# A Perceiver block on one core: split f16 second products in the first experts, one row of steps for two groups of heads, a later division in thresholded attention

**Trace summary.** The page is one execution under the profiler, slowest core; times in us unless marked ns, Lnnn a source line. Parts: engine busy times, 40 slices in busy tenths (PEclk is TensorE's granted clock), DMA queues, the critical chain, the costliest instruction groups (busy, mean ns, idle before and its releaser), DMA issues.

```text
span 1470.9 us, 37205 instructions
## 1 busy us (share of the span) xinstructions
PE 1362.7 (93%) x15348; PEld 900.3 (61%) x15348; DVE 1031.2 (70%) x1504; ACT 1105.8 (75%) x1637; POOL 109.6 (7%) x150
## 2 busy tenths in 40 slices
PE   5888887999999898999999979999999999999969
PEld 2444443677776695333333357777777777777758
DVE  6999999000001405999999988888888888888842
ACT  3777876899996335888888868888887888888810
POOL 6323211000000005000000000000000000000000
PEclk7999999999999899999999999999999999999979
DMA  4454435676765383556655567777777677899630
GB/s 141 143 190 173 157 140 157 187 177 148 178 151 169 107 278 125 188 188 222 224 186 189 189 135 135 145 144 152 152 151 151 123 139 145 174 201 185 164 124 5
DMA packets 128846, 236.51 MB, mean 161 GB/s; under 512 B 9293, under 2 KB 114215, under 8 KB 128679
## 3 DMA queue, kind: packets, MB, share of 16 engines
q1 hardware_dynamic: 128678, 234.13, 60.1%
HBM read 155.98 MB, written 78.12 MB: 159 GB/s over the span
## 4 chain that ended last, share of the span: by engine, by line
PE 79%; DVE 11%; issue 5%; ACT 3%; DMA 1%; SPq 1%; POOL 0%; POOLq 0%; DVEq 0%; ACTq 0%
PE ps L754 78%; DVE small L1479 4%; DVE W L1413 3%; DMA W<-in_ctx_dram 1%; DVE p L1413 1%; ACT W L1231 1%; DVE W L1443 1%; ACT p L1246 0%; DVE q_all L1413 0%; DVE ctxT_b L1465 0%; ACT ps L1208 0%; ACT p L1208 0%; DVE att L1413 0%; PE ps L1072 0%; DVE ctxT_a_lo L1469 0%
## 5 line engine op out<-in xcount | busy, mean ns | idle before, releaser
L1413 DVE TENSOR_TENSOR p<-ps,p 128x512 f16<-128x512 f32 (+1 forms) x467 | 350.9, 752 | 62.0 <-ACT ps L1208 59.7
L1208 ACT ACTIVATE p<-ps 128x512 f16<-128x512 f32 (+1 forms) x490 | 329.2, 682 | 79.2 <-PE ps L754 76.8
L754 PEld LDWEIGHTS ps<-q_all,W 128*128 128x128 f16 (+1 forms) x3544 | 228.7, 99 | 66.2 <-issue 11.5
L754 PE MATMUL ps<-q_all,W 128*128 128x128 f16 (+2 forms) x3544 | 262.3, 226 | 4.4 <-DVE p L1413 2.4
L1208 ACT ACTIVATE ps<-ps 128x512 f32<-128x512 f32 x392 | 235.8, 602 | 0.0
L754 PE MATMUL ps<-v,p 128*128 128x130 f16 x3136 | 168.9, 206 | 8.4 <-DVE p L1413 4.6
L754 PE MATMUL ps<-wv,ctxT_a_hi 128*128 128x512 f16 (+1 forms) x588 | 155.1, 345 | 9.7 <-DVE W L1443 5.9
L754 PEld LDWEIGHTS ps<-v,p 128*128 128x128 f16 x3136 | 146.8, 97 | 15.3 <-ACT ps L1208 6.0
L1413 DVE TENSOR_TENSOR v<-ps,v 128x512 f16<-128x512 f32 x196 | 135.5, 692 | 16.2 <-ACT v L1304 3.8
L1580 DVE COPY att<-ps 128x512 f32<-128x512 f32 x1 | 0.7, 692 | 205.2 <-PE ps L754 205.2
L754 PE MATMUL ps<-wv,ctxT_b 128*128 128x512 f16 (+1 forms) x504 | 136.6, 339 | 0.0
(11 more groups left out here) (246 smaller groups left out, 1853.5 us busy)
## 6 DMA issues: line engine op xcount, KB each, us to landing
W<-keys_hi SPq DMA_DIRECT2D x54, 896.0 KB, 8.0
W<-keys_low SPq DMA_DIRECT2D x27, 896.0 KB, 11.8
keys_hi<-p SPq DMA_DIRECT2D x75, 224.0 KB, 1.9
keys_low<-p SPq DMA_DIRECT2D x75, 224.0 KB, 1.9
keys_hi<-W SPq DMA_DIRECT2D x65, 224.0 KB, 1.9
keys_low<-W SPq DMA_DIRECT2D x65, 224.0 KB, 1.9
W<-values SPq DMA_DIRECT2D x14, 960.0 KB, 9.3
W<-in_L_ffn_W_dram SPq DMA_DIRECT2D x10, 1024.0 KB, 9.4
```

The source lines that it names most:

```text
L754: return pe.matmul(out_, lhsT, rhs, start=start, stop=stop, **kw)
L1208: return act.activation(out_, in_, ACT.Exp, scale=scale)
L1413: return dve.tensor_tensor(out_, a, b, op)
```

**Timings so far.**

| what | value |
|---|---|
| time, median of 3 runs | 1471.01 us (1468.67 to 1472.4) |
| the profiled execution: time, span | 1472.92 us, 1470.9 us |
| TensorE busy, mean granted clock | 1362.7 us (93%), 0.974 |
| VectorE, ScalarE busy | 1031.2 us (70%), 1105.8 us (75%) |
| first experts (505.8 to 560.0 us): TensorE, ScalarE, VectorE busy | 53.53, 20.18, 4.34 us of 54.2 us |
| the same stretch: granted clock, traffic | 1.00, 190 GB/s |
| seam of the groups of heads (1125 to 1135 us): TensorE, VectorE busy | 7.28, 7.88 us of 10 us |
| thresholded attention (1407 to 1420 us): TensorE, VectorE busy | 5.15, 4.87 us of 13 us |
| the same stretch: granted clock | 0.54 |

**Computes.**

```python
# first experts: top 2 of 8, F = 1024
for e in range(8):
    h = gelu(flat_x @ W1[e] + b1[e])
    eo = h @ W2[e] + b2[e]
    out = out + eo * w_e[:, None]
# second cross-attention: 16 heads of 64
attn = softmax(einsum('bhid,bhjd->bhij', q, k) * SCALE)
out = einsum('bhij,bhjd->bhid', attn, v) @ Wo + bo
# thresholded attention
probs = softmax(x @ x.T / 16)
mask = probs < 0.01
vac_sum = where(mask, probs, 0).sum(-1, keepdims=True)
casimir = broadcast_to(vac_sum, x.shape) @ W.T
sparse = where(mask, 0, probs)
out = (sparse / (sparse.sum(-1, keepdims=True) + 1e-9)) @ x + casimir * 0.01
```

**Patch.** The second products of the first experts are done as three f16 products: W2 (scaled by 32) and the hidden values are each split into a high and a low f16 part, with new passes on ScalarE and VectorE, and loads of weights are released by other semaphores. The two groups of heads become one row of 196 steps on TensorE. In thresholded attention the kept and the masked parts are turned and multiplied apart, and the division by the kept sum is done on the product.

```diff
+        WS = 32.0
+        w2_parts = [[W[:, o:o + 1024].bitcast(F16).rearrange("p (f n) -> p f n", f=NF) for o in homes]
+                    for homes in ((7616, 8640), (9664, 6144))]
+        h_parts = [[t.rearrange("p (f q) -> p f q", f=NF) for t in homes]
+                   for homes in ((v16[:, 0:1024], v16[:, 1024:2048]),
+                                 (W[:, 10688:11200].bitcast(F16), att[:, 0:512].bitcast(F16)))]
+        g_s = small[:, 224:232]
...
             for e in range(4):
-                sp.wait_ge(exp_summed, e + 1)
-                load_expert0(e + 4)
+                sp.wait_ge(hid_summed, 2 * (e + 1))
+                load_blocks(ld_exp0[e + 4], EXPERT0[e + 4][0], d["L0_ffn_W1"][e + 4])
+                sp.wait_ge(w2_split, e + 1)
+                load_blocks(ld_exp0[e + 4], EXPERT0[e + 4][1], d["L0_ffn_W2"][e + 4])
...
-                for g in range(2):
-                    for t in range(NT + 1):
-                        if t < NT:
-                            i = g * NT + t
...
+                for i in range(2 * NT + 1):
+                    g, t = i // NT, i % NT
+                    if i < 2 * NT:
...
-                        if t:
-                            weigh1(g, t - 1)
+                    if i:
+                        weigh1((i - 1) // NT, (i - 1) % NT)
...
             def down0(e):
                 b = e % 2
-                w2 = by_rows(EXPERT0[e][1], NF, D)
-                pe.wait_ge(hid_made, 2 * (e + 1))
+                (hi, low), (w_hi, w_low) = h_parts[b], w2_parts[b]
+                o = ps[:, 6 + b, 0:D]
+                pe.wait_ge(w2_split, e + 1)
                 if e >= 2:
                     pe.wait_ge(exp_added, e - 1)
                 for f in range(NF):
-                    ins = mm(ps[:, 6 + b, 0:D], hT2[b][:, f, :], w2[:, f, :], f == 0, f == NF - 1)
+                    if f % 4 == 0:
+                        pe.wait_ge(h_split, 2 * e + f // 4 + 1)
+                    mm(o, hi[:, f, :], w_hi[:, f, :], f == 0, False)
+                    mm(o, hi[:, f, :], w_low[:, f, :], False, False)
+                    ins = mm(o, low[:, f, :], w_hi[:, f, :], False, f == NF - 1)
                 ins.then_inc(exp_summed, 1)
...
+            wsum = small[:, 20:22]
+            pe.wait_ge(step_dve, D_WSUM)
+            for a in range(2):
+                ins = mm(ps[:, 7, a * P:(a + 1) * P], wsum[:, a:a + 1].to_broadcast([P, P]), ident[:, :], True, True)
+            ins.then_inc(step_pe, 1)
             turn_xn(4, 0)
             pe.wait_ge(ln_made, 5)
             for a in range(2):
                 ins = mm(ps[:, 1, 0:P], xnT[:, a, :], xnT[:, a, :], a == 0, a == 1)
             ins.then_inc(step_pe, 1)
-            wsum, vac = small[:, 20:22], small[:, 18:19]
-            pe.wait_ge(step_dve, D_VROWS)
-            pe.transpose(ps[:, 2, 0:P], prob, ident[:, :])
-            pe.transpose(ps[0:1, 2, P:2 * P], vac, ident[:, :])
-            for a in range(2):
-                ins = pe.transpose(ps[0:1, 2, (2 + a) * P:(3 + a) * P], wsum[:, a:a + 1], ident[:, :])
-            ins.then_inc(step_pe, 1)
-            pe.wait_ge(step_act, A_VT)
-            mm(ps[:, 3, 0:D], probT, xn[:, :], True, False)
-            mm(ps[:, 3, 0:D], va_rows[:, 0:P], va_rows[:, P:3 * P], False, True).then_inc(step_pe, 1)
+            pe.wait_ge(step_dve, D_MASK)
+            pe.transpose(ps[:, 2, 0:P], mask, ident[:, :]).then_inc(step_pe, 1)
+            pe.wait_ge(step_dve, D_KEPT)
+            pe.transpose(ps[:, 5, 0:P], prob, ident[:, :]).then_inc(step_pe, 1)
+            pe.wait_ge(step_act, A_MASKT)
+            mm(ps[:, 6, 0:D], kept_maskT[:, P:2 * P], w_rows, True, True).then_inc(step_pe, 1)
+            pe.wait_ge(step_act, A_KEPT)
+            mm(ps[:, 3, 0:D], kept_maskT[:, 0:P], xn[:, :], True, True).then_inc(step_pe, 1)
...
+            def cast_w2(e):
+                act.wait_ge(ld_exp0[e], 32)
+                if e >= 2:
+                    act.wait_ge(exp_summed, e - 1)
+                act.activation(w2_parts[e % 2][0], by_rows(EXPERT0[e][1], NF, D), ACT.Copy, scale=WS).then_inc(w2_cast, 1)
+            cast_w2(0)
+            cast_w2(1)
...
                     if e >= 2:
-                        act.wait_ge(exp_summed, e - 1)
+                        act.wait_ge(h_split, 2 * (e - 2) + k + 1)
...
                 if e == 0:
                     act.wait_ge(step_pe, PE_WT)
                     act.copy(wT, ps[0:8, 0, 0:P]).then_inc(step_act, 1)
+                elif e + 1 < NE:
+                    cast_w2(e + 1)
...
+            act.wait_ge(step_pe, PE_WROWS)
+            act.copy(w_rows, ps[:, 7, 0:D]).then_inc(step_act, 1)
             copy_xnT(4, 0)
-            act.wait_ge(step_dve, D_VCEN)
-            exp(prob, prob).then_inc(step_act, 1)
-            act.wait_ge(step_pe, PE_VT)
-            act.copy(probT, ps[:, 2, 0:P])
-            act.copy(va_rows, ps[0:1, 2, P:4 * P]).then_inc(step_act, 1)
+            act.wait_ge(step_dve, D_VMAX)
+            act.activation(prob, ps[:, 1, 0:P], ACT.Exp, bias=small[:, 16:17], scale=1.0 / 16).then_inc(step_act, 1)
+            act.wait_ge(step_pe, PE_MASKT)
+            act.copy(kept_maskT[:, P:2 * P], ps[:, 2, 0:P]).then_inc(step_act, 1)
+            act.wait_ge(step_pe, PE_KEPT)
+            act.copy(kept_maskT[:, 0:P], ps[:, 5, 0:P]).then_inc(step_act, 1)
...
+            def split_w2(e):
+                hi, low = w2_parts[e % 2]
+                dve.wait_ge(w2_cast, e + 1)
+                dve.scalar_tensor_tensor(out=low, in0=by_rows(EXPERT0[e][1], NF, D), scalar=WS, in1=hi, op0=ALU.mult,
+                                         op1=ALU.subtract).then_inc(w2_split, 1)
+            def split_hidden(e, k):
+                own = slice(4 * k, 4 * (k + 1))
+                hi, low = (t[:, own, :] for t in h_parts[e % 2])
+                dve.wait_ge(hid_made, 2 * e + k + 1)
+                if e >= 2:
+                    dve.wait_ge(exp_summed, e - 1)
+                settle(dve.tensor_copy(hi, hT2[e % 2][:, own, :]))
+                tt(low, hT2[e % 2][:, own, :], hi, ALU.subtract).then_inc(h_split, 1)
+            split_w2(0)
             residual(4, PE_PR, 2)
             layernorm(2)
             gate(0, 1, False)
-            residual(1, PE_B2, 3)
+            ts(g_s, g_w, 1.0 / WS, None, ALU.mult)
             for e in range(NE):
-                add_expert(e, 0)
+                for k in range(2):
+                    split_hidden(e, k)
+                if e + 1 < NE:
+                    split_w2(e + 1)
+                if e == 1:
+                    residual(1, PE_B2, 3)
+                if e:
+                    add_expert(e - 1, 0)
+            add_expert(NE - 1, 0)
...
-            tmx, ttot, vac, spr = small[:, 16:17], small[:, 17:18], small[:, 18:19], small[:, 19:20]
+            tmx, ttot, spr = small[:, 16:17], small[:, 17:18], small[:, 19:20]
             dve.wait_ge(step_pe, PE_VS)
             settle(dve.tensor_reduce(tmx, ps[:, 1, 0:P], AX.X, ALU.max))
-            ts(prob, ps[:, 1, 0:P], tmx, 1.0 / 16, ALU.subtract, ALU.mult).then_inc(step_dve, 1)
+            ts(tmx, tmx, -1.0 / 16, None, ALU.mult).then_inc(step_dve, 1)
             dve.wait_ge(step_act, A_VEXP)
             settle(dve.tensor_reduce(ttot, prob, AX.X, ALU.add))
             settle(dve.reciprocal(ttot, ttot))
             settle(ts(prob, prob, ttot, None, ALU.mult))
-            settle(ts(mask, prob, 0.01, None, ALU.is_lt))
-            settle(tt(mask, mask, prob, ALU.mult))
-            dve.tensor_reduce(vac, mask, AX.X, ALU.add)
-            settle(tt(prob, prob, mask, ALU.subtract))
+            dve.scalar_tensor_tensor(out=mask, in0=prob, scalar=0.01, in1=prob, op0=ALU.is_lt,
+                                     op1=ALU.mult).then_inc(step_dve, 1)
+            dve.wait_ge(step_dve, D_MASK)
+            tt(prob, prob, mask, ALU.subtract).then_inc(step_dve, 1)
+            dve.wait_ge(step_dve, D_KEPT)
             settle(dve.tensor_reduce(spr, prob, AX.X, ALU.add))
             settle(ts(spr, spr, 1e-9, None, ALU.add))
             settle(dve.reciprocal(spr, spr))
-            ts(prob, prob, spr, None, ALU.mult).then_inc(step_dve, 1)
-            residual(3, PE_VY, 5)
+            residual(6, PE_VMASK, 5)
+            dve.wait_ge(step_pe, PE_VY)
+            dve.scalar_tensor_tensor(out=x[:, :], in0=ps[:, 3, 0:D], scalar=spr, in1=x[:, :], op0=ALU.mult,
+                                     op1=ALU.add).then_inc(x_made, 1)
+            dve.wait_ge(x_made, 6)
```

More of the change, by code:

```diff
@@ L161, in perceiver_kernel @@
         x_made = sem("x_made")
+        w2_cast, w2_split, h_split = (sem(n) for n in ("w2_cast", "w2_split", "h_split"))
         hid_summed, hid_made, hid_act, exp_summed, exp_added = (
@@ L431, in perceiver_kernel @@
         prob, mask = scratch[:, 0:128], scratch[:, 128:256]
-        probT, va_rows = scratch[:, 256:384], scratch[0:1, 384:768]
+        kept_maskT = scratch[:, 256:512]
+        w_rows = scratch[:, 512:768]
```

(44 more changed lines are left out.)

**Effect.** About level: a run takes 0.36% less time than it did.

The changed kernel takes 1464.61 us (median of 20 runs, 1459.06 to 1470.83) against 1469.81 us (20 runs, 1463.5 to 1475.48) for the kernel before, in the same comparison. The ratio is 0.9964, with a 95% interval from 0.9952 to 0.9976: 3.5 to 7.1 us less.

What follows compares the result with a forecast made beforehand. TensorE was taken to bound the first experts, and thresholded attention to be a serial chain. 1471.0 - 5.2 (experts) - 0.2 (seam) - 3.2 (thresholded attention) = 1462.4 us, between 1458 and 1467 us.

Steps and rivals of the forecast that it cites:

- The forecast of over 0.3%: Whole kernel: faster by over 0.3% with chance 0.83; within 0.3% 0.12, slower 0.05.
- Experts in steady state: First experts, second layer: f16 products save 0.85 us per expert, 6.8 us over eight; last hidden half split late, +0.2 us.
- the 8 us at which it would have become the bound: First experts: queued conversions and handoffs make VectorE the bound, adding 1 us per expert; kernel near 1477 us.
- The head of the stage: Start of first experts: first split of W2 stands before a residual that VectorE waited only 0.91 us for, +1.4 us.
- The seam of the two groups: Between head groups: TensorE's bubble of about 2 us is filled, but next scores still wait for VectorE; only -0.2 us.
- Thresholded attention: Serial chain: small operations leave it and about 1.5 to 2 us of the last 4.29 us wait go; net -3.2 us.

**Why the prediction was right, and what its sum missed.**

The forecast was 8.6 us less (1471.0 to 1462.4 us). Measured were 5.2 us less between the medians, 1469.81 to 1464.61 us, with 3.5 to 7.1 us in the interval: faster, and within the range of 1458 to 1467 us, at about 60% of the forecast gain. The forecast of over 0.3% was met narrowly: 0.36%, with an interval from 0.24 to 0.48%.

The main cause of the outcome is two shortened stretches: the first experts (4.2 us less in the traces, 4.5 us with that part alone) and thresholded attention (3.6 us less in the traces, ratio 0.9970 with that part alone). The main loss against the forecast stands where the diff leaves the work as it is, in the 97 steps of the first group of heads in the second cross-attention: 2.5 us more in the traces.

- *Experts in steady state: an expert was to fall from 7.0 to 6.1 us, TensorE still the bound.* Right: 6.19 us, and from the second expert's first product to the last addition 6.73 us less, where the sum had 6.8 less 0.2 us. With VectorE's passes added, TensorE still shows no wait between one expert's products and the next's: VectorE works 5.0 us per expert, less than the 5.7 us forecast and far from the 8 us at which it would have become the bound.
- *The head of the stage: +1.4 us for the split of W2 ahead of a residual.* Mechanism right, size too small. The split alone costs 1.2 us (the residual starts 2.41 instead of 1.21 us after the last scaling). The sum left out that TensorE stands idle that much longer, and that its first products then ran longer at the low clock: a granted clock of 0.58 over 8.2 us, and the second expert's products 8.56 us after the normalisation instead of 7.23. With the split moved behind the layer norm, the stage took 57.26 instead of 59.92 us. The clock's part is not in every execution: in the kernel whose seam reads were left out, also with the early split, the second expert began 7.23 us after the normalisation, as before, and the stage took 58.59 us. So this term measured 1.3 to 2.7 us.
- *The seam of the two groups: only -0.2 us, since VectorE's chain stays.* Right in mechanism: the three steps took 11.22 us with one row of steps alone (11.21 before), and 9.38 us once VectorE's reads were left out. In the changed kernel they took 11.88 us: behind TensorE's wait, now one piece of 2.62 us, the products ran at a granted clock of 0.50. Behind the same wait of 2.62 us with one row of steps alone they ran at 1.00 (1131.70 to 1134.00 us of that trace), so the 0.7 us more is not in every execution, and what decides it was not found.
- *Thresholded attention: -3.2 us.* Right: 2.8 to 3.6 us.
- *What the sum had no term for.* It let the rest of the kernel stand still. But the experts' change adds 64 matmul records to TensorE's stream, and TensorE's waits without a releaser in the second pass moved to other steps. With 64 idle products and nothing else of the change they moved to the same steps, and steps 10 to 97 took about 0.7 us more (237.3 instead of 236.55 us); in the changed kernel, where a third long step came in, they took 2.6 us more than before. These waits come at every 256th of TensorE's instructions or not at all, each 1.3 to 1.8 us after a packet of instructions has landed.

The trace's other differences (the projection ahead of the second cross-attention -1.4 us, the output projection +1.5 us, the last stage -1.0 us) don't belong to the change. The first stretch took 8.5 us with one row of steps alone and 10.1 us with the experts' change alone; the last stage took 48.7 to 48.9 us in three other kernels with the old attention, so the 49.64 us of the kernel before is the odd one. The stretch from the first read of the second group's sums to the residual took either 5.6 to 5.7 or 7.1 to 7.2 us, with and without any part of the change. The view by windows shows the granted clock there (third number from the end), in the kernel before and then in the changed one:

```profile
1400.00:1403.00 3.00, 2.46 (x13) 1.80 (x13) 2.83 (x14) 0.48 (x1) 0.00 (x0) 1.00 1.07 384
```

```profile
1397.00:1400.80 3.80, 3.80 (x14) 2.71 (x11) 3.41 (x16) 0.00 (x0) 0.00 (x0) 0.65 1.06 378
```

In both, TensorE had waited 1.42 us just before; the next eight products of the projection then took 1.99 and 3.38 us. The Trainium skill ("TensorE: Matmul & The Clock Gate", Part 1: The HAM clock gate) says that the change from the slow to the full clock at the start of sustained work comes sooner or later from run to run. These two rows, behind a short wait in the middle of the work, don't show that change itself; they show the same wait followed by either clock.

Open: the three parts alone give ratios of 0.9983, 0.9970 and 0.9990, which would add to about 8 us; their intervals are wide enough for the 5.2 us of all together. The third long step is in two kernels with all three parts, but not in a third one, where the seam's reads were left out. In the two, the packet of instructions for that place landed 6 us later than in the others, 1.4 to 1.5 instead of 7.5 to 7.8 us ahead of the product; why it came late was not found.

**What to carry to other kernels.**

Filling an engine's bubble gains nothing while the chain that ends the next wait stays the same; look one wait further down before counting the bubble as a gain. When a pass is added for a bound engine's sake, place it where its own engine waits anyway: in the traces the same 2.3 us split cost 1.3 to 2.7 us ahead of a residual and nothing visible behind the layer norm, though the whole times (1464.61 and 1464.94 us) don't tell the two places apart. And leave a margin of a few microseconds in any forecast that changes the number of instructions, since stages that the diff doesn't touch can move by that: here by 0.7 to 2.6 us over 87 steps.

**What the runs showed of the hardware.**

TensorE's waits without a releaser sit at the same steps from kernel to kernel, and 64 products more ahead of them move them. The page lists a queue for instructions with 123 packets and 2.02 MB, about 16 KB each, and the kernel before has 31569 records of TensorE (products, weight loads, the sequencer's): 123 groups of 256 and a rest. All 32 such waits of over 0.3 us that the eight traces hold in the second cross-attention end at the 194th or 195th instruction of such a group, and 1.3 to 1.8 us after a packet of this queue has landed: TensorE waits there for its own instructions. Most of these places cost nothing: of 65 between 700 and 1400 us of the changed kernel, six show such a wait. Its waits of 0.97 and 1.68 us fell while the DMA engines were loading keys at about 203 GB/s; that these loads make the packets late is likely, but argued and not shown. The Trainium skill ("Runtime: NRT & Kernel Launch", Instruction fetch mechanics) says that instructions are fetched in 16 KiB blocks of 256 over a DMA queue and that crossing a block is mostly hidden; the packets' size and the distance of the waits agree, and here up to 1.68 us was not hidden in the changed kernel, and 2.24 us with the split moved.

VectorE converts 128x512 f32 in SBUF to f16 in 0.43 us, against 0.69 us for the subtraction of the same size and 0.68 us for the same conversion out of PSUM (1127.04 us of the changed kernel); the forecast had priced conversion and subtraction at about 0.7 us each. The Trainium skill ("VectorE: DVE Perf Modes", What auto-detection actually checks) says that operations with a single source in SBUF can run in a faster mode and those with two sources only when all is 16-bit; the first two of these times agree. One such conversion, at 513.00 us of the changed kernel, took 1.12 us while GpSimd filled 64x1024 elements in the same microsecond.
